# Causal scores: masks left out of the keyed ones and selected on GpSimd, one 384-column mask for the others, and other router slots

### What does this kernel compute?

```python
# causal attention, 8 heads of 16, over the 256 tokens of an image
qkv = x @ Wqkv.T + bqkv
wts = jnp.einsum('bhqd,bhkd->bhqk', q, k) / np.sqrt(hd)
wts = jax.nn.softmax(wts + mask, axis=-1)       # mask: -1e10 above the diagonal
out = jnp.einsum('bhqk,bhkd->bhqd', wts, v) ... @ Wo.T + bo
...
# experts: 4096 tokens, the best 2 of 16 experts each
router_logits = x @ router_w.T
top_vals, top_idx = jax.lax.top_k(router_logits, 2)
# y = silu(x @ gate) * (x @ up) @ down of the chosen experts, weighted by softmax(top_vals)
```

### What does the change do?

The keyed scores of the causal stage are no longer masked on TensorE. The exponentials of their diagonal blocks, 256 columns of each head, are set to zero above the diagonal by an `affine_select` on GpSimd, one slot after ScalarE's exponential, and mixing waits for that. The other scores get one mask matmul of 384 columns at the head of the slot in place of two of 128. The router's steps of the last two pairs stand 7 and 8 slots earlier (some held back by an earliest slot), and the scatters of a pair are spread over four slots, two apart, instead of one. The list of blocks is made with one block in each partition, and turned to a row by two transposes on TensorE; the linear attention stage uses the same function.

```diff
-                select(keep.mask_q[:], [[-1, P]], 0, 1, ALU.is_ge, MASKED)
-                select(keep.mask_k[:], [[1, P]], 0, -1, ALU.is_ge, MASKED).then_inc(step, 1)
+                diagonals = keep.mask_q[:].rearrange("p (t n) -> p t n", n=P)[:, 0:3:2, :]
+                select(diagonals, [[0, IMG_TILES], [-1, P]], 0, 1, ALU.is_ge, MASKED).then_inc(step, 1)
...
+        def routed(slot, offset, earliest=0):
+
+            early = {PAIRS - 2: 7, PAIRS - 1: 8}
+            return [q for q in range(PAIRS)
+                    if slot == q * SPAN + (max(offset - early[q], earliest) if q in early else offset)]
...
+                def mask_probs(n):
+
+                    pool.wait_ge(probs_ready, n + 1)
+                    diagonals = probs[:, n % HEADS, :].rearrange("p (t n) -> p t n", n=P)[:, 0:CHUNKS:2, :]
+                    nc.gpsimd.affine_select(out=diagonals, in_=diagonals, compare_op=ALU.is_ge, fill=0.0, base=0,
+                                            pattern=[[0, IMG_TILES], [1, P]], channel_multiplier=-1)\
+                        .then_inc(probs_masked, 1)
...
+                    if causal and 0 <= g - LEAD - 1 < SLOTS:
+                        mask_probs(g - LEAD - 1)
...
-                        for q in due(g, 48):
+                        for q in routed(g, 48, 43):
                             router.invert(pool, q + 1)
-                        for q in due(g, 65):
+                        for q in routed(g, 65):
                             router.mark_rows(pool, q + 1)
-                            for j in range(PAIR_TILES):
+                        for j in range(PAIR_TILES):
+                            for q in routed(g, 65 + 2 * j):
                                 router.scatter(pool, q + 1, j)
...
-                        for q in due(g, 46):
+                        for q in routed(g, 46, 42):
                             router.aggregate(dve, q + 1)
-                        for q in due(g, 50):
+                        for q in routed(g, 50, 44):
                             router.shift(dve, q + 1)
-                        for q in due(g, 59):
+                        for q in routed(g, 59):
                             router.choose_top(dve, q + 1, in_bank[0])
-                        for q in due(g, 60):
+                        for q in routed(g, 60):
                             router.choose_index(dve, q + 1)
-                        for q in due(g, 61):
+                        for q in routed(g, 61):
                             router.pick(dve, q + 1)
-                        for q in due(g, 63):
+                        for q in routed(g, 63):
                             router.place_rows(dve, q + 1, in_bank[0])
-                        for q in due(g, 64):
+                        for q in routed(g, 64):
...
-                    router.list_blocks(dve)
+                    router.list_blocks(dve, in_bank[0])
...
-                        for q in due(g, 53):
+                        for q in routed(g, 53):
                             router.norm_tiles(act, q + 1, (0,))
-                        for q in due(g, 54):
+                        for q in routed(g, 54):
                             router.norm_tiles(act, q + 1, (1, 2))
-                        for q in due(g, 55):
+                        for q in routed(g, 55):
                             router.norm_tiles(act, q + 1, (3,))
                     if router:
-                        for q in due(g, 57):
+                        for q in routed(g, 57):
                             router.channels(act, q + 1, in_bank[0])
-                        for q in due(g, 60):
+                        for q in routed(g, 60):
...
+                    if causal:
+                        nc.tensor.matmul(bank[:, 0:width], keep.ident_bf[:], keep.mask_q[:], start=True, stop=False)
                     start = 0
...
-                                                split[1][:, buffer, h, 0:keys], start=True, stop=not causal)
-                        if causal:
-                            last = nc.tensor.matmul(bank[:, stop - P:stop], keep.ident_bf[:], keep.mask_q[:],
-                                                    start=False, stop=True)
+                                                split[1][:, buffer, h, 0:keys], start=not causal,
+                                                stop=not causal or tile == IMG_TILES - 1)
...
-                                                split[0][:, buffer, h, after:PIXELS], start=True, stop=not causal)
-                        if causal:
-                            last = nc.tensor.matmul(cols[:, 0:P], keep.ident_bf[:], keep.mask_k[:], start=False,
-                                                    stop=True)
+                                                split[0][:, buffer, h, after:PIXELS], start=True, stop=True)
...
-                    pe.wait_ge(probs_ready, SPAN * q + HEADS * p + 4 * half + 4)
+                    pe.wait_ge(probs_masked if causal else probs_ready, SPAN * q + HEADS * p + 4 * half + 4)
...
-                        for q in due(g, 56):
+                        for q in routed(g, 56):
                             pe.wait_ge(low_ready[1], min(q + 5, PAIRS))
+                            if q > 0:
+                                pe.wait_ge(router.counted, q + 1)
                             router.turn_tokens(pe, q + 1, in_bank[0])
-                        for q in due(g, 58):
+                        for q in routed(g, 58):
                             router.logits_of(pe, q + 1, in_bank[0])
-                        for q in due(g, 62):
+                        for q in routed(g, 62):
                             router.rank(pe, q + 1, in_bank[0])
+                if router:
+                    router.turn_tables(pe, in_bank[0])
...
-        over = [1, blocks, E]
-        link(nc.vector.tensor_tensor(self.past[:], self.through[0:1, :].unsqueeze(1).to_broadcast(over),
-                                     self.block_number[:].unsqueeze(2).to_broadcast(over), ALU.is_le))
-        link(nc.vector.tensor_reduce(self.expert_f[:], self.past[:], AXIS.X, ALU.add))
-        link(nc.vector.tensor_tensor(self.past[:], self.past[:], self.need[0:1, :].unsqueeze(1).to_broadcast(over),
-                                     ALU.mult))
+        link(nc.vector.tensor_scalar(self.past[:], self.through[:], self.block_number[:, 0:1], None, ALU.is_le))
+        nc.vector.tensor_reduce(self.tables[:, 0:1], self.past[:], AXIS.X, ALU.add)
+        link(nc.vector.tensor_tensor(self.past[:], self.past[:], self.need[:], ALU.mult))
         link(nc.vector.tensor_reduce(self.first_f[:], self.past[:], AXIS.X, ALU.add))
-        link(nc.vector.tensor_tensor(self.row_start[:], self.block_number[:], self.first_f[:], ALU.subtract))
-        link(nc.vector.tensor_scalar(self.row_start[:], self.row_start[:], float(P), None, ALU.mult))
-        link(nc.vector.scalar_tensor_tensor(self.row_start[:], self.expert_f[:], float(moe.region), self.row_start[:],
-                                            ALU.mult, ALU.add))
-        link(nc.vector.tensor_scalar(self.expert_f[:], self.expert_f[:], float(E - 1), None, ALU.min))
-        nc.vector.tensor_copy(self.block_row[:], self.row_start[:])
-        link(nc.vector.tensor_copy(self.block_expert[:], self.expert_f[:]))
+        link(nc.vector.tensor_tensor(self.first_f[:], self.block_number[:], self.first_f[:], ALU.subtract))
+        link(nc.vector.tensor_scalar(self.first_f[:], self.first_f[:], float(P), None, ALU.mult))
+        link(nc.vector.scalar_tensor_tensor(self.tables[:, 1:2], self.tables[:, 0:1], float(moe.region),
+                                            self.first_f[:], ALU.mult, ALU.add))
+        nc.vector.tensor_scalar(self.tables[:, 0:1], self.tables[:, 0:1], float(E - 1), None, ALU.min)\
+            .then_inc(self.tables_made, 1)
+        dve.wait_ge(self.tables_turned, 1)
+        nc.vector.tensor_copy(self.block_row[:], bank[0:1, P:P + blocks])
+        link(nc.vector.tensor_copy(self.block_expert[:], bank[0:1, 0:blocks]))
+
+    def turn_tables(self, pe, bank):
+
+        pe.wait_ge(self.tables_made, 1)
+        for i in range(2):
+            last = self.nc.tensor.transpose(bank[0:1, i * P:(i + 1) * P], self.tables[:, i:i + 1], self.keep.ident[:])
+        last.then_inc(self.tables_turned, 1)
```

More of the change, by code:

```diff
@@ L186, in _ @@
                 nc.gpsimd.memset(keep.mask_q[:], 0.0)
-                nc.gpsimd.memset(keep.mask_k[:], 0.0)
                 nc.gpsimd.memset(keep.minus_half[:], -0.5)
@@ L444, in attention_stage @@
         peak_rows, peak_rows_cleared = sems("peak_rows", 2), sems("peak_rows_cleared", RING)
-        keyed_ready, probs_ready = sem("keyed_ready"), sem("probs_ready")
+        keyed_ready, probs_ready, probs_masked = sem("keyed_ready"), sem("probs_ready"), sem("probs_masked")
         mixed_ready, mixed_copied, mixedT_ready = sem("mixed_ready"), sem("mixed_copied"), sem("mixedT_ready")
@@ L1403, in _ @@
```

(13 more changed lines are left out.)

### What does the profiler show before the change?

How to read it: one execution, slowest core, us unless ns; L and a number is a source line. 1 busy time by engine, 2 the same in 40 slices (tenths; PEclk the granted TensorE clock), 3 DMA queues, 4 the chain that set the end, 5 groups by cost and what they waited for, 6 DMA issues and landing times. The chain is left out here.

```text
span 950.8 us, 19896 instructions
## 1 busy us (share of the span) xinstructions
PE 708.7 (75%) x5731; PEld 592.4 (62%) x5732; DVE 548.2 (58%) x1815; ACT 499.7 (53%) x1087; POOL 404.5 (43%) x527
## 2 busy tenths in 40 slices
PE   0447999998557787269972799999998408999913
PEld 0125677766346676159971688788886308999912
DVE  5947788877237776425533666777665332444426
ACT  2622666676535666147640244555556207888824
POOL 3035444420023565326654111145434634888824
PEclk9857999999968988569995699999999557999965
DMA  4006333432062000112214544445532122333227
GB/s 141 0 14 162 99 92 98 112 102 58 2 178 48 22 24 24 44 51 71 69 34 90 162 129 140 131 143 148 143 109 60 43 67 74 95 91 91 75 79 205
DMA packets 111947, 83.64 MB, mean 88 GB/s; under 512 B 23169, under 2 KB 106241, under 8 KB 111873
## 3 DMA queue, kind: packets, MB, share of 16 engines
q1 hardware_dynamic: 103232, 67.72, 26.8%
q0 software_dynamic: 6912, 14.22, 4.5%
q10 hardware_dynamic: 1728, 0.79, 0.3%
HBM read 28.61 MB, written 19.47 MB: 51 GB/s over the span
## 5 line engine op out<-in xcount | busy, mean ns | idle before, releaser
L867 ACT ACTIVATE a_probs<-a_keyed 128x512 f32<-128x512 f32 (+1 forms) x256 | 137.5, 542 | 127.7 <-PE a_keyed L1047 74.4
L1024 PE MATMUL a_score<-k_split,q_split 128*128 128x256 f32 (+1 forms) x512 | 145.3, 356 | 16.7 <-DMA k_split<-a_k_low 13.7
L2138 POOL DMA_INDIRECT m_y_rows<-m_b_y_now,m_b_answer_at x120 | 117.3, 977 | 59.6 <-issue 46.8
L2218 PE MATMUL m_b_h<-m_b_xT,m_b_w_now 128*128 128x128 f32 x960 | 131.8, 282 | 1.4 <-ACT m_b_w_now L2164 1.4
L1044 PE MATMUL a_keyed<-q_split,k_split 128*128 128x256 f32 (+1 forms) x512 | 122.7, 312 | 1.2 <-DMA q_split<-a_peak_parts 1.2
L2218 PEld LDWEIGHTS m_b_h<-m_b_xT,m_b_w_now 128*128 128x128 f32 x960 | 121.4, 198 | 2.3 <-issue 2.3
L1024 PEld LDWEIGHTS a_score<-k_split,q_split 128*128 128x128 f32 x512 | 92.6, 203 | 47.4 <-issue 36.0
L1797 POOL DMA_INDIRECT m_x_rows<-m_r_rows,m_r_row_to x96 | 95.7, 997 | 40.0 <-issue 23.1
L718 DVE TENSOR_REDUCE a_chunk_peak<-a_score 128x3 f32<-128x384 f32 x128 | 70.8, 554 | 49.3 <-PE a_score L1028 47.2
L718 DVE TENSOR_REDUCE a_peak<-a_score 128x2 f32<-128x512 f32 x128 | 86.2, 685 | 20.8 <-PE a_score L1024 20.4
L1044 PEld LDWEIGHTS a_keyed<-q_split,k_split 128*128 128x128 f32 x512 | 91.7, 198 | 3.8 <-ACT a_probs L867 2.4
(11 more groups left out here) (276 smaller groups left out, 1451.2 us busy)
## 6 DMA issues: line engine op xcount, KB each, us to landing
q_split<-a_q_high SPq DMA_DIRECT2D x64, 128.0 KB, 2.4
k_split<-a_k_high SPq DMA_DIRECT2D x64, 128.0 KB, 2.5
q_split<-a_q_low SPq DMA_DIRECT2D x64, 128.0 KB, 2.5
k_split<-a_k_low SPq DMA_DIRECT2D x64, 128.0 KB, 2.4
m_b_x_now<-m_x_rows SPq DMA_DIRECT2D x120, 64.5 KB
m_found<-m_y_rows SPq DMA_DIRECT2D x8, 512.0 KB
xin<-in_x SPq DMA_DIRECT2D x4, 512.0 KB
m_w_in<-in_L_ffn_W SPq DMA_DIRECT2D x1, 2048.0 KB
```

Source lines behind the costliest of these rows:

```text
L867: nc.scalar.activation(probs[:, n % HEADS, 0:width], keyed_bank[n % 2][:, 0:width], ACT.Exp, scale=DH ** -0.5).then_inc(probs_ready, 1)
L1024: last = nc.tensor.matmul(bank[:, start:stop], split[0][:, buffer, h, tile * P:(tile + 1) * P], split[1][:, buffer, h, 0:keys], start=True ...
L2138: pool.indirect_dma_start(out=y_rows, out_offset=bass.IndirectOffsetOnAxis(ap=answer_at[i][:], axis=0), in_=y_now[i][:], in_offset=None)\
L2218: last = nc.tensor.matmul(bank_h[i % 2][:, cols], w_now[i % STAGED][:, cols], xT[i][:], start=True, stop=True)
```

### How long did it take before?

| | |
|---|---|
| time, median of three runs | 952.64 us (951.75 to 954.07) |
| the profiled execution: its time, its span | 952.58 us, 950.8 us |
| busy of the span: TensorE, VectorE, ScalarE, GpSimd | 708.7, 548.2, 499.7, 404.5 us |
| causal scores, first and last start | 527.3 us, 716.2 us |
| 527 to 717 us, busy: TensorE, VectorE, ScalarE, GpSimd | 185.04, 132.33, 98.59, 58.49 us |
| 527 to 717 us: granted clock, share of DMA engines busy | 0.96, 0.47 |
| 717 to 729 us, busy: TensorE, GpSimd | 10.57, 8.72 us of 12 |
| 729 to 774 us, busy: TensorE, VectorE, GpSimd | 15.92, 21.21, 26.84 us of 45 |

### What was predicted before the run?

The prediction took TensorE to set the pace of the causal stage, with GpSimd as full beside the scatters. From 952.6 us it took 11 off for early slots, added 2 for late ones, took 1 off for the tail: 943 us, range 929 to 956.

### What happened to the run time?

New time over old: 0.9895, so faster.

The changed kernel takes 943.96 us (median of four runs, 941.58 to 945.88), the kernel before 953.33 us (951.75 to 954.07, four runs). The ratio is 0.9895, with a 95% interval of 0.9863 to 0.9926. The profiled execution took 945.88 us, with a span of 943.7 us.

The account below looks back on a forecast made before the run.

Parts of the forecast that it names:

- The slot: Causal scores on TensorE: 0.50 us for four score matmuls plus 0.16 us for one mask, 0.66 us, 0.2 us less.
- The reason I gave: Causal slot against the unmasked first attention stage's (0.87 against 0.60 us): small mask matmuls cost more than their columns.
- Slots 0 to 64: Causal stage before the scatters: GpSimd has room, so 64 x 0.2 gives 13 us, of which about 11 expected.
- Slots from 65 on: Causal slots where each pair also brings eight scatters: no gain expected, perhaps 2 us lost.
- The first reason: Slots from 65 on: GpSimd needs 24 us for a pair, as much as TensorE's 23.7 us before.
- The second reason: Slots from 65 on: mixing must wait for GpSimd's selects; with GpSimd's load, no gain, perhaps 2 us lost.
- The slower case: Selects queue behind scatters on GpSimd and stall mixing, 952.6 - 11 + 20 = 962 us; chance of slower 0.16.
- five bursts: Scatter bursts in the causal stage, each stalling mixing for 4 us in the slower case, 20 us.
- The tail: End of the causal stage: gains little, 1 us for the earlier router slots; successive pairs' scatters chained by free row buffers.
- The faster list of blocks: Tail: the block list already ends at 770.15 us, under the last scatter issued at 773.38 us, so little gain.
- The sum: Whole kernel: 952.6 - 11 + 2 - 1, about 943 us, with chance 0.74 of being faster.

### Why was the prediction right in its sum, and where its steps missed?

**The main cause.** The kernel became 9.4 us faster because TensorE, which sets the pace of the causal scores, needs less time for a slot, and the waits for GpSimd's selects give back less than that. A slot with nothing but scores fell from 0.87 us to 0.58 us. Two runs split it. With the one 384-column mask alone a slot took 0.77 us and the kernel 0.9895 of its time before. With the keyed masks gone as well, the router's new slots in place and no selects, the kernel took 0.9700 of it. Counted from the first causal score to the end of the profiled execution, before took 423.5 us, the wide mask alone 415.8, all masks changed without selects 401.3, and the change as made 411.1: about 22 us gained on TensorE and about 10 us given back for GpSimd's selects. These are single executions.

**The slot.** I forecast 0.66 us for the new slot and 0.2 us saved. It took 0.58 us: the saving of 0.29 us was under-sized. The reason I gave held: the small bf16 masks between the fp32 matmuls cost more than their columns. A mask of 384 columns in place of two of 128 made the slot 0.10 us shorter, though it has more columns. Whether their type, their shortness or the weight load that each brings is what costs, no run tells apart. The page "TensorE: Matmul & The Clock Gate" of the Trainium skill, section "Back-to-back issue gap", says that the spacing of a stream of matmuls is set by loading the weights and by multiplying together. The trace agrees in that five matmuls and five loads take less than eight of each at 0.58 against 0.87 us; which part of the saving is the loads' was not measured by itself.

**Slots 0 to 64.** I forecast about 11 us, and pairs 0 to 3 gained 12.9 us (from 90.3 to 77.4 us). That is 0.20 us for a slot on average, less than the 0.29 us of a bare slot. TensorE's busy time in these pairs fell by 15.6 us (from 87.7 to 72.1), and its idle time rose from 2.6 to 5.3 us. The selects are not the reason, since without them these pairs took 77.1 us; what holds TensorE there was not tried. In pairs 0 and 1 the granted clock may have a part that is not the change's: it was 0.69 and 0.94 before, 0.77 and 1.00 in the changed kernel. Pairs 2 and 3, at 1.00 in both, gained 6.5 of the 12.9 us, again 0.20 us for a slot.

**Slots from 65 on.** I forecast no gain, perhaps 2 us lost, for two reasons: GpSimd would need 24 us for a pair, about what TensorE needed, and mixing would have to wait for the selects. Pairs 4 to 7 gained 2.7 us. The first reason missed. GpSimd was busy for 18.6 us in each of pairs 4 and 5 (the 0.30 us gaps between scatters not counted) and not for 24, in part because a select took 408 ns and not the 0.5 us that I had priced. TensorE's need was off too: I took the stage's mean of 23.7 us, where each of these two pairs had taken 25.9. GpSimd's load did not limit these pairs: with the same selects on spare tiles, for which mixing doesn't wait, GpSimd was busy for 68.0 us in pairs 4 to 7 (68.3 in the changed kernel), and the pairs took 88.2 us, as without any selects (88.1), against 95.7. The second reason held, and it is a matter of GpSimd's order: the wait for a select costs some 7.5 us there. TensorE's busy time in these pairs fell from 96.3 to 80.8 us, and its idle time rose from 2.0 to 15.0 us, of which 7.3 are left without the selects. Of those the trace puts 3.9 us down to the router's ranking, which waits for VectorE, and 1.9 us to the output product, which waits for ScalarE. TensorE's wait in the changed kernel looks like this in the timeline, one pair's scatters with the selects between them:

```profile
639.08 1.06 POOL L1814 DMA_INDIRECT m_x_rows<-m_r_rows,m_r_row_to  x1 [0.79 <-DVE m_r_row_to L1940]
...
640.44 0.96 POOL L1814 DMA_INDIRECT m_x_rows<-m_r_rows,m_r_row_to  x1 [0.30 <-issue]
...
641.41 0.41 POOL L582 TENSOR_SCALAR_AFFINE_SELECT a_probs<-a_probs 128x256 f32<-128x256 f32 x1
...
641.97 0.86 PE L1083 MATMUL a_out<-a_probs,a_values 128*32 128x256 f32 x16 [1.65 <-POOL a_probs L582]
```

Two scatters stand ahead of the select, and mixing waits 1.65 us.

**The slower case.** I had named stalls of 4 us in each of five bursts, 962 us, as the way to a slower kernel, and took it for a chance of the change as it stands. What I missed is that spreading the scatters over four slots is what keeps the change from it. With the eight scatters in one slot and all else as changed, the kernel took 999.28 us, 1.0404 of before, and each burst cost a pair some 9 us (34.5 us against 25.3), though GpSimd did the same work. With only the masks changed it took 991.46 us. The router part alone took 959.71 us against 959.10 and is worth nothing without the selects. The two parts can't be added up: alone, the one loses 3.4%, the other gains nothing, and together they gain 1.05%. As built, with the scatters spread, the stalls were far shorter: in pairs 4 to 7 of the changed kernel no wait of mixing for a select was longer than 1.7 us.

**The tail.** I forecast 1 us gained. From the last score to the last mixing the changed kernel took 23.2 us where it had taken 18.5, since the last selects come late: from 705 us on TensorE waited 3.8 us for two of them. From there to the last scatter it gained 1.6 us. The tail thus lost 3.1 us: this step missed, in sign too, because I left the selects out of it. The faster list of blocks gained nothing, as forecast: it was done 6.1 us ahead of the last scatter.

**The sum.** 12.9 + 2.7 - 3.1 = 12.5 us from the first causal score to the last scatter (12.4 without the rounding). The profiled execution started its causal scores 5.3 us later than that of before, at 532.6 us and not at 527.3, and its span was 7.1 us shorter. Over all eight kernels this start lay between 527.3 and 534.4 us, with the old list of blocks between 527.3 and 532.1 and with the new one between 527.9 and 534.4, so whether the change has a part in the 5.3 us is open. The median time fell by 9.4 us, where 10 were forecast. The match is partly luck: the earlier gain was under-sized by 2 us and the late pairs by 5, and the tail over-sized by 4.

**What stays open.** With the same selects on spare tiles, for which mixing doesn't wait, the kernel took 0.9787 of before. By the stage's own time, 7.1 of the selects' 9.8 us are mixing's wait (411.1 to 404.0 us) and 2.7 us GpSimd's load (404.0 to 401.3 us). These are single profiled executions, and the first of them was not profiled together with the other two. By the medians the split is 1.1 and 0.9 points, with intervals of 0.4 points to either side for the run with the spare tiles, and 6.0 us of the difference between that run and the one without selects lie before the first causal score, where both kernels do the same. How large the load's share is can't be said closer. Nor do the medians and the stage agree on the selects' whole price: without them the ratio fell by 2.0 points, about 19 us, where the stage has 9.8 us and the two profiled executions differ by 14.5 us, 4.7 of them before the first causal score.

### What carries over to other kernels?

When work moves from the engine that sets the pace to one that has room on average, look at what stands in that engine's queue in a row: here 128 selects of 0.4 us stood behind eight scatters of 1.26 us each, GpSimd had time to spare all the same, and spreading the scatters over four slots decided between 1.0404 and 0.9895 of the old time. Bf16 masks of 128 columns between fp32 matmuls cost more than their columns say here, so a single wider mask may beat two narrow ones. Before moving anything off the engine, try the part that needs no other engine: by the medians the one wide mask alone gave as much as the whole change (0.9895 for both, each to 0.4 points), and by the stage's own time in single executions 7.7 of 12.4 us.

### What did the runs show of the hardware?

- An indirect DMA holds GpSimd for 0.96 us, and when the next one stands right behind it, that one starts 0.30 us later. A select right behind one started at once (640.44 + 0.96 = 641.40, and 641.41 us). The page "DMA: Bandwidth & Descriptors" of the Trainium skill, section "SWDGE vs HWDGE vs iDMA", says that DMAs issued from GpSimd get their descriptors from software there. That fits GpSimd being busy for most of the 10 us of eight of them.
- A wait of TensorE can cost more than its length. After the 9.24 us of idleness in the run with the masks alone the granted clock was 0.50 (1.2 GHz) for the next 3.3 us, and the two 512-column matmuls took 2.08 us where they took 1.12 us in the changed kernel (the row below); from 660 us on the clock was 1.00 again. With the eight scatters in one slot TensorE was busy for 89.0 us in pairs 4 to 7, at a mean granted clock of 0.85, where the same work took 80.8 us at 1.00: 2 us for each burst beside its wait. In the changed kernel, with waits of at most 1.7 us in these pairs, the clock stayed at 1.00.

```profile
642.76 1.12 PE L1012 MATMUL a_in<-a_xnT,a_wq 128*128 128x512 f32 x2
```

- VectorE's subtract-and-scale over 128 columns takes 0.33 to 0.35 us in 26 of its 32 instructions of the causal stage, and 0.92 to 1.38 us in the other six, which are the ones beside an add of two tiles of 512 columns on GpSimd. From the timeline of the changed kernel:

```profile
587.76 0.34 DVE L707 TENSOR_SCALAR a_xh<-t,a_moments,a_rstd 128x128 f32<-128x128 f32 x1
...
588.39 1.27 POOL L559 TENSOR_TENSOR t<-t,a_found 128x512 f32<-128x512 f32 x1
...
588.48 1.27 DVE L707 TENSOR_SCALAR a_xh<-t,a_moments,a_rstd 128x128 f32<-128x128 f32 x1
```

  Both end within 0.1 us of each other. The page "VectorE: DVE Perf Modes" of the Trainium skill, section "Two Vector instructions with no wait between them", names a second SBUF read interface that VectorE shares with GpSimd, for instructions with two SBUF tensor inputs or in a 2-port perf mode. This one reads one tensor, and whether it runs in such a mode no run here shows; no run tried the pair of them alone.
- The stage of linear attention, whose code is the same in the changed kernel and in the one without selects, issued its last scatter at 404.0 us in one profiled execution and at 397.3 us in the other, with a mean granted clock of 0.79 and 0.81 from 240 to 400 us. Differences of some 6 us between single executions can come from there.
